# An adaLN, attention, LSTM and quantized FFN kernel: rounding into preset byte cells, new shares of the FFN's work, the cell's tanh in PSUM

### Which function is being tuned?

```python
# x: (16, 128, 128); every product below has 128 input features, I = 352
x = x + attention(modulated(x, cond))          # causal, 16 heads of 8, ternary weights
def lstm(x, h0, Wx, Wh, b):                    # 128 steps, one after the other
    def step(h, c):
        a = xw_t + h @ Wh
        i, f, o = sigmoid(a[:, :H]), sigmoid(a[:, H:2*H]), sigmoid(a[:, 2*H:3*H])
        c = f * c + i * tanh(a[:, 3*H:])
        return o * tanh(c), c
def act_fake_quant(x, clip_factor):            # ONE scale for the whole tensor
    scale = sigmoid(clip_factor) * max(abs(x)) / 127
    return clip(round(x / scale), -128, 127) * scale
def weight_fake_quant(w):
    scale = max(abs(w), axis=1) / 127
    return clip(round(w / scale), -128, 127) * scale
def ffn(x):
    xq = act_fake_quant(x, clip_x)
    h = silu(xq @ wq_gate.T) * (xq @ wq_up.T)
    return act_fake_quant(h, clip_down) @ wq_down.T
return x + ffn(lstm(x, cond, Wx, Wh, b))
```

### Which lines change?

Integers are no longer made by adding and subtracting a large constant. Each float16 element of `xq` and `hq` is preset to 1024 during the late recurrent steps, and one operation writes `value * scale + 128`, converted to an unsigned byte, into the low byte of the element, which then reads as 1024 + 128 + q. A second matmul per bank with the constant -(1024 + 128) accumulates the weights' part of the offset away. The twelve units go over four pairs of banks instead of three, six products to VectorE (before: four) and six to GpSimd (before: eight). The roundings are shared among the engines by tables. The maximum over partitions is one transpose of a broadcast column and one reduction in all partitions. From step 88 the tanh of the cell is written to a PSUM bank. The values of the attention's four blocks are computed batch by batch with the four blocks in a row, where before one step took one block. The last step's filler matmuls go, the last store is split in two, and the sigmoid of the clip factors moves into the recurrence.

```diff
+BYTE = 128.0
+CELL = 1024.0
...
+        xq_byte = xq[:, :].bitcast(U8).rearrange("p (t two) -> p t two", two=2)[:, :, 0]
+        hq_byte = hq.rearrange("p k t -> p (k t)").bitcast(U8).rearrange("p (k t two) -> p k t two", k=IC, two=2)[:, :, :, 0]
...
-        POOLED = IC - 1
-        PIECES_H = [(0, slice(k, k + 1)) for k in range(IC)] + [(c, slice(0, IC)) for c in range(1, NQUAD - 1)] + [
-            (NQUAD - 1, slice(k, k + 1)) for k in range(IC)]
-        ON_DVE = IC
+        FFN_UNITS = [(c, k) for c in range(NQUAD) for k in ORDER]
+        ON_DVE = (0, 2, 4, 6, 8, 11)
+        ON_POOL = (1, 3, 5, 7, 9, 10)
+        DVE_WORK = (("product", 0), ("largest", 0), ("product", 2), ("largest", 2), ("largest", 1), ("product", 4), ("largest", 4),
+                    ("largest", 3), ("product", 6), ("largest", 6), ("largest", 5), ("product", 8), ("largest", 8), ("largest", 7),
+                    ("largest", 9), ("product", 11), ("largest", 11), ("largest", 10))
+        GU_BANKS = ((2, 3), (6, 7), (4, 5), (0, 1))
+        DOWN_BANKS = (2, 3, 6, 7)
+        ROUND_X = {0: "dve", 1: "act", 2: "dve", 3: "dve"}
+        ROUND_H = {(0, 0): "dve", (0, 1): "act", (0, 2): "pool", (1, 0): "act", (1, 1): "pool", (1, 2): "dve",
+                   (2, 0): "act", (2, 1): "act", (2, 2): "pool", (3, 0): "act", (3, 1): "pool", (3, 2): "dve"}
+        PIECES_OUT = [(c, slice(c * QUAD, (c + 1) * QUAD)) for c in range(NQUAD - 1)] + [
+            (NQUAD - 1, slice((NQUAD - 1) * QUAD + h * QUAD // 2, (NQUAD - 1) * QUAD + (h + 1) * QUAD // 2)) for h in range(2)]
+        CELLS_AT, H_CELLS_AT, CELL_PIECES = 102, 114, NQUAD + 1
...
+        APART_FROM, APART_BANK = 88, 5
+
+        def tanh_at(t):
+            return bank[APART_BANK][:, 0:B] if t >= APART_FROM else tanh_c[:, :]
...
+            for m, n in enumerate(ON_POOL):
+                c, k = FFN_UNITS[n]
+                rows = unit_rows(k)
+                gp.wait_ge(up_done, m + 1)
+                G.tensor_tensor(h_ffn[0:rows, k, c * QUAD:(c + 1) * QUAD], silu_p[0:rows, m % 2, :],
+                                up_p[0:rows, m % 2, :], ALU.mult).then_inc(h_pool, 1)
+            gp.wait_ge(xscales, 2)
+            gp.wait_ge(cells, CELL_PIECES + NQUAD * IC)
+            for c, k in of_engine(ROUND_H, "pool"):
+                tok, rows = slice(c * QUAD, (c + 1) * QUAD), unit_rows(k)
+                G.tensor_scalar(hq_byte[0:rows, k, tok], h_ffn[0:rows, k, tok], xscale[0:rows, 5:6], BYTE, ALU.mult,
+                                ALU.add).then_inc(hq_pool, 1)
...
-                A.activation(tanh_c[:, :], gates_sb[:, nxt, GATES * B:], ACT.Tanh, scale=0.5).then_inc(tanh_done, 1)
+                A.activation(tanh_at(t), gates_sb[:, nxt, GATES * B:], ACT.Tanh, scale=0.5).then_inc(tanh_done, 1)
...
-                A.activation(hidden[:, tok], hidden[:, tok], ACT.Copy, scale=xscale[:, 1:2], bias=MAGIC).then_inc(xrounded, 1)
+                A.activation(xq_byte[:, tok], hidden[:, tok], ACT.Copy, scale=xscale[:, 1:2], bias=BYTE).then_inc(xq_act, 1)
...
+            for n, (c, k) in enumerate(FFN_UNITS):
+                rows = unit_rows(k)
+                gate, up = GU_BANKS[n % len(GU_BANKS)]
+                ac.wait_ge(gateup, 2 * n + 1)
+                if n in ON_POOL:
+                    m = ON_POOL.index(n)
+                    if m >= 2:
+                        ac.wait_ge(h_pool, m - 1)
+                    A.activation(silu_p[0:rows, m % 2, :], bank[gate][0:rows, :], ACT.Silu,
+                                 scale=gu_scale[0:rows, 0, k:k + 1]).then_inc(silu_done, 1)
...
-            for c, ks in PIECES_H:
-                tok = slice(c * QUAD, (c + 1) * QUAD)
-                A.activation(h_ffn[:, ks, tok], h_ffn[:, ks, tok], ACT.Copy, scale=xscale[:, 5:6],
-                             bias=MAGIC).then_inc(hrounded, 1)
+            ac.wait_ge(cells, CELL_PIECES + NQUAD * IC)
+            for c, k in of_engine(ROUND_H, "act"):
+                tok, rows = slice(c * QUAD, (c + 1) * QUAD), unit_rows(k)
+                A.activation(hq_byte[0:rows, k, tok], h_ffn[0:rows, k, tok], ACT.Copy, scale=xscale[0:rows, 5:6],
+                             bias=BYTE).then_inc(hq_act, 1)
...
-            def values(k):
-                pe.wait_ge(modT_ready, k + 1)
-                if k == 0:
+            def values(n):
+                pe.wait_ge(modT_ready, BLOCKS)
+                if n == 0:
                     claim(V_BANK)
-                for bt in range(B):
-                    ins = E.matmul(bank[V_BANK][head_rows(k), bt * NV:(bt + 1) * NV], modT[:, k, bt, :], tw_out[:, NQK:NQKV],
-                                   start=True, stop=True, tile_position=(0, ROWS * k))
-                if k == BLOCKS - 1:
+                for bt in range(n * B // len(VALUES_AT), (n + 1) * B // len(VALUES_AT)):
+                    for k in range(BLOCKS):
+                        ins = E.matmul(bank[V_BANK][head_rows(k), bt * NV:(bt + 1) * NV], modT[:, k, bt, :], tw_out[:, NQK:NQKV],
+                                       start=True, stop=True, tile_position=(0, ROWS * k))
...
-            def spread_max(n):
+            def spread_max(n, dst):
                 pe.wait_ge(amax_part, n + 1)
-                E.transpose(bank[0][0:1, 0:P], amax[:, 4 * n:4 * n + 1], ident_f[:, :]).then_inc(amax_row, 1)
-                pe.wait_ge(amax_one, n + 1)
-                E.matmul(bank[1][:, 0:1], ones_row[:, :], amax[0:1, 4 * n + 1:4 * n + 2], start=True,
-                         stop=True).then_inc(amax_all, 1)
-
-            spread_max(0)
+                E.transpose(bank[dst][:, 0:P], amax[:, 4 * n:4 * n + 1].broadcast_to([P, P]), ident_f[:, :]).then_inc(amax_all, 1)
+
+            offset = less_offset[:, :].unsqueeze(1).broadcast_to([P, 4, P])
+
+            def emptied_unit(n):
+                c, k = FFN_UNITS[n]
+                pe.wait_ge(silu_done, n + 1)
+                if n in ON_POOL:
+                    pe.wait_ge(up_done, ON_POOL.index(n) + 1)
+                else:
+                    pe.wait_ge(h_done, ON_DVE.index(n) + 1)
+
+            def offsets(n):
+                c, k = FFN_UNITS[n]
+                rows = unit_rows(k)
+                for m, dst in enumerate(GU_BANKS[n % len(GU_BANKS)]):
+                    E.matmul(bank[dst][0:rows, :], fqT[:, m, k, 0:rows], offset, start=True, stop=False, skip_group_check=True)
+
+            def gate_up(n):
+                c, k = FFN_UNITS[n]
+                rows = unit_rows(k)
+                for m, dst in enumerate(GU_BANKS[n % len(GU_BANKS)]):
+                    E.matmul(bank[dst][0:rows, :], fqT[:, m, k, 0:rows], xq[:, c * QUAD:(c + 1) * QUAD], start=False, stop=True,
+                             skip_group_check=True).then_inc(gateup, 1)
+
+            def down_offsets(c):
+                for k in range(IC):
+                    rows = unit_rows(k)
+                    E.matmul(bank[DOWN_BANKS[c]][:, :], fqT[0:rows, 2, k, :], less_offset[0:rows, :].unsqueeze(1).broadcast_to([rows, 4, P]),
+                             start=(k == 0), stop=False, skip_group_check=True)
+
+            AHEAD = 2
             pe.wait_ge(fqT_ready, 2)
-            for c in range(NQUAD):
-                pe.wait_ge(xq_ready, c + 1)
-                for i, k in enumerate(ORDER):
-                    n, rows = c * IC + i, (P if k < IC - 1 else I_LAST)
-                    if c >= 1:
-                        pe.wait_ge(silu_done, n - IC + 1)
-                        if i < POOLED:
-                            pe.wait_ge(up_done, (c - 1) * POOLED + i + 1)
-                        else:
-                            pe.wait_ge(h_done, c)
-                    for m in range(2):
-                        ins = E.matmul(bank[2 + 2 * i + m][0:rows, :], fqT[:, m, k, 0:rows],
-                                       xq[:, c * QUAD:(c + 1) * QUAD], start=True, stop=True)
-                    ins.then_inc(gateup, 1)
-            spread_max(1)
+            pe.wait_ge(cells, CELL_PIECES)
+            for n in range(AHEAD):
+                offsets(n)
+            spread_max(0, 0)
+            offsets(AHEAD)
+            for n, (c, k) in enumerate(FFN_UNITS):
+                if k == ORDER[0]:
+                    eng = ROUND_X[c]
+                    pe.wait_ge({"dve": xq_dve, "act": xq_act}[eng], of_engine(ROUND_X, eng).index(c) + 1)
+                if n > AHEAD:
+                    if n >= len(GU_BANKS):
+                        emptied_unit(n - len(GU_BANKS))
+                    else:
+                        pe.wait_ge(xscales, 1)
+                    offsets(n)
+                gate_up(n)
+            emptied_unit(len(FFN_UNITS) - 4)
+            down_offsets(0)
+            down_offsets(1)
+            emptied_unit(len(FFN_UNITS) - 3)
+            down_offsets(2)
+            down_offsets(3)
+            emptied_unit(len(FFN_UNITS) - 2)
+            spread_max(1, 4)
+            idle(6, 5)
             for c in range(NQUAD):
                 for k in range(IC):
```

(188 more changed lines are left out.)

77 lines of the change are left out of this document (29 added, 48 removed), and 2 rows, old and new, of the table FILLER.

### What does the profiler show before the change?

How to read it: one execution, slowest core, us unless ns; L and a number is a source line. 1 busy time by engine, 2 the same in 40 slices (tenths; PEclk the granted TensorE clock), 3 DMA queues, 4 the chain that set the end, 5 groups by cost and what they waited for, 6 DMA issues and landing times.

```text
span 326.0 us, 9462 instructions
## 1 busy us (share of the span) xinstructions
PE 269.4 (83%) x3614; PEld 159.7 (49%) x3614; DVE 228.8 (70%) x1091; ACT 180.6 (55%) x560; POOL 44.9 (14%) x89
## 2 busy tenths in 40 slices
PE   6978878998989989998998999989778777759243
PEld 2545645775666556565555666554434434322100
DVE  4777976768778777786776876556565655567775
ACT  7456955555667767667536665543244242269480
POOL 6713320000002000000100000010000000006533
PEclk9899979699999999999889999999999999985855
DMA  4600000000000000000000000000000000000003
GB/s 112 182 1 4 4 0 2 3 2 2 2 6 0 2 3 2 3 3 2 2 2 3 2 3 3 2 0 2 3 0 2 1 3 2 0 1 0 2 0 129
DMA packets 3773, 4.05 MB, mean 12 GB/s; under 512 B 1168, under 2 KB 2448, under 8 KB 3728
## 3 DMA queue, kind: packets, MB, share of 16 engines
q1 hardware_dynamic: 3360, 3.28, 3.5%
q10 hardware_dynamic: 368, 0.16, 0.2%
HBM read 2.40 MB, written 1.05 MB: 11 GB/s over the span
## 4 chain that ended last, share of the span: by engine, by line
PE 43%; DVE 32%; ACT 16%; issue 6%; DMA 1%; ACTq 0%; DVEq 0%
PE bank L1327 16%; PE bank L1391 7%; ACT tanh_c L947 6%; ACT gates_sb L942 5%; DVE prod L1840 5%; DVE h_hi L1848 5%; DVE gates_sb L1843 5%; DVE neg_max L1624 3%; PE bank L1236 2%; PE bank L1094 2%; PE bank L1229 2%; PE bank L1171 2%; DVE h_ffn L1915 1%; PE bank L1148 1%; PE bank L1057 1%
## 5 line engine op out<-in xcount | busy, mean ns | idle before, releaser
L1391 PE MATMUL bank<-ident_b,zero_w 128*128 128x512 bf16 x275 | 80.2, 386 | 0.0
L942 ACT ACTIVATE gates_sb<-bank 128x64 f32<-128x64 f32 x128 | 28.7, 224 | 68.1 <-PE bank L1327 65.7
L1327 PEld LDWEIGHTS bank<-h_hi,wh_hi 128*128 128x128 f16 x508 | 23.3, 97 | 72.8 <-DVE h_hi L1848 65.8
L1327 PE MATMUL bank<-h_hi,wh_hi 128*128 128x16 f16 x508 | 32.7, 172 | 23.6 <-DVE h_hi L1848 22.4
L1840 DVE SCALAR_TENSOR_TENSOR prod<-gates_sb 128x32 f32<-128x32 f32 x128 | 24.5, 191 | 37.3 <-ACT gates_sb L942 33.4
L947 ACT ACTIVATE tanh_c<-gates_sb 128x16 f32<-128x16 f32 x128 | 27.6, 216 | 40.9 <-DVE gates_sb L1843 37.9
L1848 DVE TENSOR_TENSOR h_hi<-o_scaled,tanh_c 128x16 f16<-128x16 f32 x128 | 22.4, 175 | 25.1 <-ACT tanh_c L947 24.8
L1327 PE MATMUL bank<-h_lo,wh_hi 128*128 128x16 f16 x508 | 32.5, 172 | 0.0
L1327 PE MATMUL bank<-h_hi,wh_lo 128*128 128x16 f16 x508 | 31.0, 169 | 0.0
L1391 PEld LDWEIGHTS bank<-ident_b,zero_w 128*128 128x128 bf16 x275 | 22.1, 98 | 18.0 <-issue 8.6
L743 ACT ACTIVATE probs<-bank,gain_max 128x512 f32<-128x512 f32 (+1 forms) x44 | 29.4, 675 | 1.5 <-PE bank L1103 0.6
(11 more groups left out here) (245 smaller groups left out, 460.8 us busy)
## 6 DMA issues: line engine op xcount, KB each, us to landing
xT_sb<-xT SPq DMA_DIRECT2D x4, 256.0 KB, 4.9
outT<-probs SPq DMA_DIRECT2D x4, 256.0 KB, 2.8
wh_sb<-Wh SPq DMA_DIRECT2D x1, 256.0 KB, 2.8
wx_sb<-Wx SPq DMA_DIRECT2D x1, 256.0 KB, 4.9
ffn_nat<-w_down SPq DMA_DIRECT2D x1, 176.0 KB, 3.3
ffn_nat<-w_gate SPq DMA_DIRECT2D x1, 128.0 KB, 3.8
ffn_nat<-w_up SPq DMA_DIRECT2D x1, 128.0 KB, 3.4
w_nat<-w_qkv ACTq DMA_DIRECT2D x1, 64.0 KB, 1.9
```

The costliest lines, as they stand in the source:

```text
L942: A.activation(gates_sb[:, now, 0:GATES * B], bank[(t // BANK_STEPS) % 2][:, slot:slot + GATES * B], ACT.Tanh, scale=scale).then_inc(gates ...
L1327: ins = E.matmul(bank[dst][:, col:col + B], w[:, g * P:(g + 1) * P], h[:, part, :], start=False, stop=True, skip_group_check=True)
L1391: E.matmul(bank[1 - ((t + 1) // BANK_STEPS) % 2][:, :], zero_w[:, :], ident_b[:, :].unsqueeze(1).broadcast_to([P, 4, P]), start=False, sto ...
```

### How long did it take before?

| | before |
|---|---|
| measured time, median of 3 (lowest to highest) | 326.85 us (326.46 to 326.95) |
| profiled execution: its own time / its span | 327.84 us / 326.0 us |
| mean granted TensorE clock, share of full | 0.931 |
| busy: TensorE / VectorE / ScalarE / GpSimd | 269.4 / 228.8 / 180.6 / 44.9 us |
| chain that ended last: TensorE / VectorE / ScalarE / issue | 43% / 32% / 16% / 6% |

### What did the forecast say?

The prediction took the unhidden chain after the last recurrent step, 37.4 of 326.0 us, as where the change acts; five terms sum to -11.0 us, plus 0.2 for the PSUM tanh, giving 316.0 us, range 312.5 to 319.5.

### Faster or slower?

New time over old: 0.9595, so faster.

The kernel after the change took 313.88 us (median of 4; 312.79 to 314.77) against 326.89 us (326.46 to 326.95) before. The ratio is 0.9595 with a 95% interval of 0.9553 to 0.9637: 13.0 us less, about 4%.

A forecast was written before the change was run, and what follows sets the result against it.

The forecast's parts named there:

- the FFN's part: Chain from the last recurrent step to the end: five terms, summing to -11.0 us.
- the tanh in PSUM: Recurrence, 40 steps: a few hundredths of a microsecond each in an unknown direction, counted as +0.2 us.
- the second rounding: With down product and results, 12.6 us: three passes in series become one shared by three engines, 6.3 us left, -6.3.
- The last stage's limit: Second rounding to last result: VectorE's 5.0 us at full clock, 7.1 us at half clock; 6.3 taken.
- The roundings: Last stage, after the second maximum: ScalarE five at 0.57 us, GpSimd four at 0.62, VectorE three at 0.75.
- The gate and up stage: Gate and up products, 15.6 us: VectorE becomes the limit at 11.9 us, about 13.6 with filling and draining, -2.0.
- First maximum and rounding: Maximum and rounding of x after the last recurrent step: 3.9 us falls to 2.0 us, -1.9.
- The second maximum: Between gate and up and the second rounding, 2.0 us: the same shortening as the first maximum, -0.6 us.
- The clock: Gate and up: TensorE at half clock, 48 matmuls take 24 us; with other costs about 329 us; slower 0.03.
- the side-by-side values touch four early steps only: Attention's value matmuls in the early recurrent steps: only four steps touched, no time counted.
- a slower read by VectorE: Recurrence, tanh in PSUM: the PSUM operand adds 0.06 us to each of 40 steps, part of the slower case.
- The last store: End of the kernel: the last store is half as large, -0.2 us.

### Why was the prediction right, and where it was not?

The forecast was 316.0 us in a range of 312.5 to 319.5; the measured time is 313.88 us against 326.89 us before. The direction and the FFN's part were right. The two parts of the change in the recurrence, the order of the value matmuls and the tanh in PSUM, were not.

**The main cause: the second rounding is one pass, shared by three engines, and not three passes.** This stage, with the down product and the results, went from 12.6 to 5.8 us, 6.8 of the 14.1 us between the profiled executions. The forecast was -6.3 us. With the three passes alone put back into the new kernel the stage took 12.55 us again, and the kernel 320.84 us. With the old passes and TensorE kept at full clock by matmuls of zeros the stage took 12.66 us, so the half clock of the down product had not been a cause. In the chain of waits of the kernel before, ScalarE leads for the first 3.4 us, and from 313.54 us on VectorE is the chain to the last result: clips, one subtraction, clips, results.

```profile
310.10 0.72 ACT h_ffn L979
...
311.43 2.09 ACT h_ffn L979 x2
...
313.54 1.24 DVE h_ffn L1915
...
314.80 1.22 DVE mods L1918
316.02 0.86 DVE h_ffn L1915
...
317.07 2.77 DVE h_ffn L1915 x3
...
319.99 2.07 DVE probs L1922 x3
```

So the three passes cost in two ways: VectorE waits 1.9 us in this stage for ScalarE's additions, and it has 10.65 us of work (5.73 us after), as it clips every piece. The run with the three passes put back also had the old pieces and the old shares of the engines, so how much comes from fewer passes and how much from sharing them otherwise is not shown apart.

**The last stage's limit was VectorE, as forecast at full clock, but 5.8 us and not 5.0.** The roundings were the term that was sized too small: VectorE's three took 0.76, 1.19 and 1.09 us (0.75 each forecast), GpSimd's four 1.25, 1.12, 0.69 and 1.12 us (0.62 each forecast, which was the first of the old subtractions; six of them took 0.69 us on average). The write into bytes is not what made them slow. In this trace a rounding on one of these two engines is long, by about 0.35 to 0.55 us, when it began while a rounding on the other was running, and short when it did not; a result on VectorE, which reads PSUM, took its 0.75 us beside GpSimd. The first pair and a later one:

```profile
302.68 0.76 DVE L2000 SCALAR_TENSOR_TENSOR mods<-h_ffn,xscale,byte_mid 128x512 uint8<-128x512 f32 x1
302.75 1.25 POOL L650 TENSOR_SCALAR mods<-h_ffn,xscale 96x512 uint8<-96x512 f32 x1 [3.33 <-DVE xscale L1948]
```

```profile
305.08 0.69 POOL L650 TENSOR_SCALAR mods<-h_ffn,xscale 96x512 uint8<-96x512 f32 x1
305.22 1.09 DVE L2000 SCALAR_TENSOR_TENSOR mods<-h_ffn,xscale,byte_mid 96x512 uint8<-96x512 f32 x1
```

In the kernel without the offset matmuls VectorE's last rounding began 0.02 us ahead of GpSimd's instead, and it took 0.74 us and GpSimd's 1.21 us:

```profile
303.17 0.74 DVE L1991 SCALAR_TENSOR_TENSOR mods<-h_ffn,xscale,byte_mid 96x512 uint8<-96x512 f32 x1
```

VectorE's three roundings together are 0.8 us above their forecast, which is the 0.8 us between 5.0 and 5.8. The forecast stood between full and half clock in this stage and took 6.3 us for it; the clock was 1.00 and the time 5.8 us, so two errors nearly cancel, and that is luck.

**The gate and up stage: forecast 13.6 us, measured 13.6 us, for the reason given.** VectorE's work sets it, 12.66 us busy of 13.61: six products 4.4 us, twelve reductions 7.7 us, two roundings of x 0.9 us. The forecast had 11.9 us without those roundings; its allowance for filling and draining covered them. With the old shares alone put back it took 14.79 us, so 1.2 us come from moving two products off GpSimd, each of which had cost ScalarE a second pass.

**First maximum and rounding: forecast -1.9 us from 3.9 us, measured -2.2 us from the last step's gates on.** The stage itself came to 1.9 us where 2.0 us were forecast; another 0.2 us is the last step, which no longer has the high and low halves ahead of its maximum. The second maximum gave 0.5 us (forecast 0.6). No run put these pieces back alone: both figures are what the two traces differ by.

**The clock was forecast as a risk and became a small gain.** Doubling the gate and up matmuls to 48 was feared as the way to a slower kernel, with TensorE at half clock. In fact the offset matmuls kept TensorE busy while the maxima were taken, and the granted clock was 1.00 (2.4 GHz) from the last step to the end; the whole gate and up stage then ran in 13.6 us. Without the offset and idle matmuls the clock fell to means of 0.74, 0.50 and 0.58 in the three stages (0.50 is 1.2 GHz), and from the last gates to the end it took 1.2 us longer. So the doubling cost nothing here, and the clock is worth about 1.2 us to the new kernel and about 0.3 us to the old one, where TensorE was not what the stages waited for.

**The step that failed: "the side-by-side values touch four early steps only", with no term for them.** Four steps are enough when TensorE's side work is on their chain. In each of them 32 matmuls of 32 columns (16 float32 products, each shown as two) took 1.20 us at full clock, block by block; with the four blocks, which write to four different groups of 32 partitions of PSUM, in a row they take 0.46 us. Two timeline rows, of the old order at full clock and of the new:

```profile
61.98 1.20 PE L1171 MATMUL bank<-twT,mods 128*32 128x32 f32 x32
```

```profile
63.02 0.46 PE L1199 MATMUL bank<-twT,mods 128*32 128x32 f32 x32
```

At full clock the steps from 2 to 10 take 16.62 us in the old order and, in the kernel before with only this order changed, 14.86 us: -1.76 us. The four groups are 2.96 us shorter together, so 1.2 us of them had been off the chain. The page TensorEngine Tiling (Array Packing) of the Trainium skill says under "Key Properties" that different tiles can work in parallel; this trace agrees, 1.20 against 0.46 us.

**The other step that failed: the tanh in PSUM was counted as +0.2 us in an unknown direction; it gave 1.3 us.** The operation, done for every step from 88 on, shortened from 216 to 187 ns, and the hidden state of each step starts sooner. With the tanh put back to SBUF the stretch from step 88 to the last step took 69.40 us instead of 67.99 us. The page ScalarE: Activation LUTs of the Trainium skill says, under "Step-by-step: what each stage is for", that ScalarE reaches PSUM faster than SBUF; by that rule, the trace agrees, at 29 ns for each write. The risk that was feared, a slower read by VectorE, did not show: its two operations on the tanh took 171 and 164 ns from PSUM against 176 and 168 ns from SBUF.

**The last store: forecast -0.2 us, measured +0.1 us.** Half the bytes did not end the program sooner, 3.40 us after the last result against 3.30 us. The new results come closer together, and the last store landed 0.17 us behind the one ahead of it; in the kernel without the offset matmuls, whose results lie further apart, the end came 2.60 us after the last one.

Together the forecast had -11.0 us for the FFN, where 11.3 were measured, and +0.2 us for the recurrence, where the values and the tanh gave -3.1 us. Half-clock stretches of the recurrence and of what lies ahead of it moved by about +0.3 us net between the two profiled executions, which closes the sum at -14.1 us. The medians, 13.0 us apart, are nearer to the forecast's 10.8 us because the profiled execution of before lay 1.0 us above its median.

What stays open: why the half-clock stretches of the recurrence lie where they do. They differ from trace to trace: the time to step 0 lay between 51.98 us, at full clock from 40 us on, and 55.59 us, and the three steps from 57 on between 5.3 and 6.97 us. They are why medians here do not resolve an effect of 1 us.

### What carries over to other kernels?

Count passes behind a whole-tensor maximum before anything else, and add up what they leave to each engine: one conversion that rounds by itself replaced three passes here, and the stage fell to less than half its time. Price an operation from rows in which the other engines do what they will do beside it: the same rounding on VectorE took 0.75 us or 1.1 to 1.2 us, by whether GpSimd's was already running when it began. Check whether side work on TensorE is on the chain in the few steps where it is heaviest; small matmuls that write to different groups of 32 partitions should alternate and not come group by group. Read effects of a few hundredths of a microsecond a step from the period in the trace, since a median of some runs can't show them.

### What did the runs show of the hardware that had not been expected?

- A ScalarE operation of 128 x 16 elements took 187 ns into PSUM and 216 ns into SBUF, and VectorE, multiplying that PSUM operand by one in SBUF, took 171 ns against 176 ns with both in SBUF.
- 32 matmuls of 32 columns took 1.20 us when consecutive ones wrote to the same 32 partitions of PSUM, and 0.46 us when they went round four groups of 32 partitions.
- Of roundings on VectorE (both tensor inputs in SBUF) and on GpSimd that overlapped, the one that began while the other ran paid: VectorE's took 1.09 to 1.19 us then and 0.74 to 0.76 us otherwise; GpSimd's multiply and add of 96 x 512 float32 into every second byte took 1.25 us then and 0.69 us otherwise. VectorE's results, with one input in PSUM, kept their 0.75 us beside GpSimd.
